# Group 0's chunk sums: made whole on GpSimd and VectorE instead of in part on TensorE

## The chip, the cores and the metric

One core of a Trainium2 chip runs the whole program. The metric is the time of one execution in microseconds, taken on the device; the median of the runs is compared. A core has four computing engines, each with its own instruction queue that is worked off in order: TensorE (matrix products, results into PSUM), VectorE, ScalarE and GpSimd. A fifth queue, SyncE, issues the transfers here. Engines wait for each other by semaphores only.

## The reference, cut to what matters

The program is one decoder layer: cross attention (8 sequences of 224 queries over 750 keys, width 512, 16 heads of 32) with a residual, and then a gated feed-forward part whose weights and inputs are quantised in blocks of 16. The change is in the softmax of the attention alone:

```python
scores = jnp.einsum('bhqd,bhkd->bhqk', qh, kh) / jnp.sqrt(jnp.float32(D_K))
probs = jax.nn.softmax(scores, axis=-1)
ctx = jnp.einsum('bhqk,bhkd->bhqd', probs, vh)
```

The kernel keeps the exponentials undivided, multiplies them by V, and computes beside that the sum of the exponentials over the 750 keys, by which the product is divided later.

## The kernel before, in words

The function `attend` runs over 8 batches, and in each over 4 groups of 4 heads. The 750 keys are 6 chunks (NCH) of 125, and lie on the partitions; the 224 queries (SQ) lie along the free dimension. So the exponentials of a head, `probs[:, h, :]`, are 125 partitions by 6 x 224 columns. ScalarE makes them in 3 pairs of chunks, 448 columns at a time (line 857), from scores that TensorE has just made (line 1039).

A sum over the keys is a sum over 6 chunks and over 125 partitions. The sum over partitions is TensorE's: a product with a matrix of ones (line 1172). The sum over chunks is partly made before that, into `half_sum`:

- In groups 1 to 3, 2 or 3 heads (POOL_HEADS) are summed by GpSimd in `full_sums`: chunks 0-1 plus 2-3 (line 768, 448 columns), plus chunks 4-5 (line 772), and the two halves of that added (line 775, 224 columns). The other heads (DVE_HEADS) are VectorE's, in `head_sums`, in the same three steps (lines 925, 930, 933). TensorE then sums one chunk per head.
- In group 0, GpSimd makes one addition per head for all four heads (`half_sums`, line 760: 672 columns, chunks 0-2 plus 3-5), and TensorE sums the three chunks that are left, in one accumulation. VectorE sums nothing.

The order of the work on each engine is written out by `unit_plan` and the loops over it; no scheduler moves anything. In group 0 every batch also quantises four weight items, one after each head, and each passes through three engines: scales on VectorE (lines 131, 134, 137, 139), ratios on GpSimd (line 147), magnitudes on ScalarE (line 154, queued behind the second exponential of a head), codes on VectorE (lines 161 and 164), values on GpSimd (line 172). In GpSimd's queue the order in group 0 is, for each head: the sum, the values of this item, the ratios of the next. After group 0, GpSimd splits the next batch's context (`ctx_lo`, line 753, four instructions), and then begins the sums of group 1.

At the end of a group TensorE multiplies the exponentials by V (line 1162), with three tiles of early scores for a later group's row maxima put in between (line 1018); VectorE reduces these tiles (line 911). There are two buffers for such tiles, so each tile waits for the reduction of the one before the last. Then come the waits for the sums and the sum matmuls (line 1172). In group 0 the products also wait for the last piece of V, which ScalarE copies (line 881) right behind the magnitudes of the fourth item. In VectorE's queue, the last head's sum stands at the end of a group: its first addition, one reduction of an early tile, the other two additions, and the other reductions.

Of the kernel before, what the change touches and what calls it, by code (L numbers as in the profile page):

```python
# [17 lines left out]
ALU = mybir.AluOpType  # L18
# [4 lines left out]
B, SQ, D = 8, 224, 512  # L23
# [470 lines left out]
def attend(nc, ctxT, bk, q_s, w_items, w_s, att_s, wk_hi, wk_lo, wv_hi, wv_lo, kstack, qstack,  # L494
# [9 lines left out]
    with ExitStack() as ctx:  # L504
        def sb(name, shape, dt=F32):
            return ctx.enter_context(nc.sbuf_tensor(name, shape, dt))
# [7 lines left out]
        bk_sb = sb("bk_sb", [P, G])  # L514
        v_sb = sb("v_sb", [CH, NCH, D])
        probs = sb("probs", [CH, HG, NCH * SQ])
        half_sum = sb("half_sum", [CH, HG, 3 * SQ])
        ones = sb("ones", [CH, DK])
        identity = sb("identity1", [P, P])
        mx, neg = sb("mx", [QT, 2 * HG]), sb("neg", [QT, 4 * HG])  # L520
# [38 lines left out]
        HALF = NCH // 2  # L559
        PAIRS = HG * HALF  # L560

        POOL_HEADS, DVE_HEADS = (HG, 2, 3, 3), (0, 2, 1, 1)
        K_DMAS, Q_DMAS, M_DMAS = 3 * HG, 3, 2
        AHEAD = 3
        FIRST_PIECES = 2 * AHEAD
# [27 lines left out]
        def dve_sums_count(b, g, h):  # L593

            return b * sum(DVE_HEADS) + (sum(DVE_HEADS[:g + 1]) - HG + h + 1)
# [145 lines left out]
        @block.gpsimd  # L741
        def _(pool):
            pool.memset(ones[:, :], 1.0).then_inc(const_ready, 1)
            pool.wait_ge(const_ready, 1)
            pool.memset(zeros[:, :], 0.0).then_inc(const_ready, 1)
            pool.wait_ge(const_ready, 2)
            make_identity(pool, identity, const_ready, 2)

            def split_ctx(b):

                for c in (0, 2) if isinstance(b, int) and b == 0 else range(KC):
                    pool.wait_ge(ctx_hi_ready, b * KC + (c + 1))
                    nc.gpsimd.tensor_tensor(ctx_lo[:, c, :], ctx_raw[:, c, :],  # L753
                                            ctx_hi[:, c, :].bitcast(F32), ALU.subtract
                                            ).then_inc(ctx_lo_ready, 1)

            def half_sums(b, h):

                pool.wait_ge(probs_ready, b * (G * PAIRS) + (HALF * h + HALF))
                nc.gpsimd.tensor_tensor(half_sum[:, h, :], probs[:, h, 0:3 * SQ],  # L760
                                        probs[:, h, 3 * SQ:6 * SQ], ALU.add).then_inc(sums_ready, 1)

            def full_sums(b, g, h):

                n = 2 * (b * sum(POOL_HEADS[1:]) + (sum(POOL_HEADS[1:g]) + h))
                two = half_sum[:, h, 0:2 * SQ]
                pool.wait_ge(probs_ready, b * (G * PAIRS) + (PAIRS * g + HALF * h + 2))
                nc.gpsimd.tensor_tensor(two, probs[:, h, 0:2 * SQ], probs[:, h, 2 * SQ:4 * SQ], ALU.add  # L768
                                        ).then_inc(pool_added, 1)
                pool.wait_ge(probs_ready, b * (G * PAIRS) + (PAIRS * g + HALF * h + HALF))  # L770
                pool.wait_ge(pool_added, n + 1)
                nc.gpsimd.tensor_tensor(two, two, probs[:, h, 4 * SQ:6 * SQ], ALU.add  # L772
                                        ).then_inc(pool_added, 1)
                pool.wait_ge(pool_added, n + 2)
                nc.gpsimd.tensor_tensor(half_sum[:, h, 0:SQ], half_sum[:, h, 0:SQ],
                                        half_sum[:, h, SQ:2 * SQ], ALU.add).then_inc(sums_ready, 1)

            pool.wait_ge(const_ready, 4)
            split_ctx(0)

            def batch(b, last):
                quant.ratios(pool, b * W_BATCH, 0, wt[:, 0, :], 512)
                wait(pool, pv_done, b * G)
                for h in range(HG):
                    half_sums(b, h)
                    quant.values(pool, b * W_BATCH + h, h % 2, wt[:, h, :], 512)
                    if h + 1 < W_BATCH:
                        quant.ratios(pool, b * W_BATCH + (h + 1), (h + 1) % 2, wt[:, h + 1, :], 512)
                if not last:
                    split_ctx(b + 1)  # L790
                for g in range(1, G):
                    pool.wait_ge(pv_done, b * G + g)
                    for h in range(POOL_HEADS[g]):
                        full_sums(b, g, h)
                if last:
                    scale_att(nc, pool, 0, att_lo, att_r, att_in, r_in, att_scaled)

            batches(pool.Fori, batch)
# [98 lines left out]
        def _(dve):  # L897
# [20 lines left out]
            def head_sums(b, g, h, part):  # L918

                n = 2 * (b * sum(DVE_HEADS) + (sum(DVE_HEADS[:g + 1]) - HG + h))  # L920
                two = half_sum[:, h, 0:2 * SQ]
                if part == 0:
                    dve.wait_ge(pv_done, b * G + g)
                    dve.wait_ge(probs_ready, b * (G * PAIRS) + (PAIRS * g + HALF * h + 2))
                    nc.vector.tensor_tensor(two, probs[:, h, 0:2 * SQ], probs[:, h, 2 * SQ:4 * SQ], ALU.add
                                            ).then_inc(dve_added, 1)
                else:
                    dve.wait_ge(probs_ready, b * (G * PAIRS) + (PAIRS * g + HALF * h + HALF))
                    dve.wait_ge(dve_added, n + 1)
                    nc.vector.tensor_tensor(two, two, probs[:, h, 4 * SQ:6 * SQ], ALU.add  # L930
                                            ).then_inc(dve_added, 1)
                    dve.wait_ge(dve_added, n + 2)
                    nc.vector.tensor_tensor(half_sum[:, h, 0:SQ], half_sum[:, h, 0:SQ],
                                            half_sum[:, h, SQ:2 * SQ], ALU.add).then_inc(dve_sums_ready, 1)
# [38 lines left out]
            def batch(b, last):  # L973
                for g in range(G):
                    plan, pieces = plans[g, last]
                    if g == 0:
                        dve.wait_ge(items_loaded, b * 16 + 16)
                        quant.scales(dve, b * W_BATCH, 0, wt[:, 0, :], 512)
                    if last and g == 2:

                        dve.wait_ge(sums_in, 16)
                        nc.vector.reciprocal(recips[:, :], recips[:, :]).then_inc(recips_ready, 1)
                    for op, *at in plan:
                        if op == "max":
                            maximum(b * G + (g + 1), *at)
                            if at == [HG - 1, 1]:
                                negate(b * G + (g + 1))
                        elif op == "fill":
                            n, kind, k, quarter = at
                            if kind == "K" and quarter == KC - 1:  # L990
                                k_lo((g + AHEAD) % G, side(g, n, last), k,
                                     b * (2 * G) + (2 * (g + AHEAD) + k + 1))
                        elif op == "head" and g == 0:
                            h = at[0]
                            quant.codes(dve, b * W_BATCH + h, wt[:, h, :], 512)
                            if h + 1 < W_BATCH:
                                quant.scales(dve, b * W_BATCH + (h + 1), (h + 1) % 2, wt[:, h + 1, :], 512)
                        elif op == "head" and POOL_HEADS[g] <= at[0] < HG - 1:
                            for part in range(2):
                                head_sums(b, g, at[0], part)  # L1000

                    for part in range(2):
                        if g > 0:
                            head_sums(b, g, HG - 1, part)
                        if has_early(g, last):
                            early_maxima(b * G + (g + 2), (range(1), range(1, EARLY))[part])

# [3 lines left out]
        def _(pe):  # L1011
# [88 lines left out]
            def batch(b, last):  # L1100
                for g in range(G):
# [62 lines left out]
                                             probs[:, h, c * SQ:(c + 1) * SQ],  # L1164
                                             start=(c == 0), stop=(c == NCH - 1))
                    pe.wait_ge(sums_ready, sums_count(b, g, POOL_HEADS[g] - 1))
                    if g > 0:
                        pe.wait_ge(dve_sums_ready, dve_sums_count(b, g, HG - 1))
                    chunks = 1 if g > 0 else HALF
                    for c in range(chunks):  # L1170
                        for h in range(HG):
                            last_mm = nc.tensor.matmul(side_banks[bank][h * DK:(h + 1) * DK, SQ:2 * SQ],  # L1172
                                                       ones[:, :], half_sum[:, h, c * SQ:(c + 1) * SQ],
                                                       start=(c == 0), stop=(c == chunks - 1))
                    last_mm.then_inc(pv_done, 1)

            batches(pe.Fori, batch)
# [566 lines left out]
```

## Time and profile before

| | |
|---|---|
| time of the kernel before, median of 3 runs | 1148.36 us (1144.7 to 1148.79) |
| time of the profiled execution | 1149.01 us |
| its span, first to last instruction | 1147.2 us |
| TensorE busy | 1057.7 us, 92% |
| VectorE busy | 810.9 us, 71% |
| GpSimd busy | 533.6 us, 47% |
| ScalarE busy | 516.0 us, 45% |
| mean granted clock of TensorE, share of full speed | 0.976 |

The busy shares are averages over the whole program; the attention's eight batches lie between about 110 and 725 us, and are looked at one by one. In the rows, PE is TensorE, PEld its weight loads, DVE VectorE, ACT ScalarE, POOL GpSimd. An instruction that has been issued but must wait for a port counts as busy, so a duration above the usual one is itself a sign of waiting.

### The profile page before, as it was taken

How to read it: one execution, taken by the hardware profiler on the slowest of the kernel's cores; microseconds unless marked ns; L12 is line 12 of the kernel's file. 1: busy time of each engine (PE TensorE's matmuls, PEld its weight loads, DVE VectorE, ACT ScalarE, POOL GpSimd, SP SyncE). 2: the span in 40 equal slices, each digit the busy share in tenths (PEclk: the TensorE clock that was granted, in tenths of full speed). 3: DMA queues.
4: the chain of work that ended last, by engine and by line, in shares of the span. 5: the costliest groups of instructions: out<-in, count | busy, mean ns of one | idle time of the engine just before them, and what ended most of it. 6: DMA issues, size and time to landing. Idle time of an engine off the chain costs nothing. (4 is left out here: it accounts for less than half of the span.)

```text
span 1147.2 us, 21074 instructions
## 1 busy us (share of the span) xinstructions
PE 1057.7 (92%) x7004; PEld 862.6 (75%) x7004; DVE 810.9 (71%) x1232; ACT 516.0 (45%) x964; POOL 533.6 (47%) x435
## 2 busy tenths in 40 slices
PE   5977999999999999999999998387999999999997
PEld 5876777678677787776777775266888888888885
DVE  6946687778787876877777776589666666666643
ACT  3432554554645645545556445354333333333321
POOL 4011755754656647547657456425343334333311
PEclk9988999999999999999999999699999999999998
DMA  8566265264453562543535517611111122211000
GB/s 281 182 185 172 49 174 142 79 167 111 115 162 96 169 163 76 159 119 93 163 97 146 153 36 261 216 42 47 55 56 59 61 67 69 67 63 55 28 19 27
DMA packets 93213, 128.48 MB, mean 112 GB/s; under 512 B 13680, under 2 KB 52976, under 8 KB 93168
## 3 DMA queue, kind: packets, MB, share of 16 engines
q1 hardware_dynamic: 93168, 127.90, 38.7%
q8 instruction: 26, 0.43, 0.2%
q14 instruction: 19, 0.16, 0.0%
HBM read 63.53 MB, written 27.23 MB: 79 GB/s over the span
## 5 line engine op out<-in xcount | busy, mean ns | idle before, releaser
L911 DVE TENSOR_REDUCE mx<-max_banks 112x1 f32<-112x752 f32 x256 | 236.1, 935 | 65.5 <-PE max_banks L1018 63.7
L857 ACT ACTIVATE probs<-score_bank 125x448 f32<-125x448 f32 x384 | 203.3, 542 | 85.9 <-PE score_bank L1039 81.1
L1018 PE MATMUL max_banks<-kstack,qstack 96*112 96x376 f32 x512 | 144.2, 363 | 14.7 <-DVE mx L911 11.4
L1039 PE MATMUL score_bank<-qstack,kstack 98*125 98x224 f32 x768 | 152.8, 287 | 2.7 <-DMA qstack<-mrow 1.5
L1039 PEld LDWEIGHTS score_bank<-qstack,kstack 98*125 98x125 f32 x768 | 131.3, 190 | 22.8 <-ACT probs L857 7.9
L95 PE MATMUL gu_banks<-w_hi,yT_hi 128*128 128x512 f32 (+1 forms) x336 | 126.0, 375 | 3.8 <-DVE raw_buf L1508 3.8
L97 PE MATMUL gu_banks<-w_hi,yT_lo 128*128 128x512 f32 (+1 forms) x336 | 124.7, 371 | 0.0
L1018 PEld LDWEIGHTS max_banks<-kstack,qstack 96*112 96x112 f32 x512 | 75.8, 178 | 63.1 <-issue 35.5
L768 POOL TENSOR_TENSOR half_sum<-probs 125x448 f32<-125x448 f32 x64 | 73.5, 1149 | 103.0 <-ACT probs L857 103.0
L1162 PE MATMUL side_bank<-probs,v_sb 125*32 125x224 f32 x1536 | 99.9, 366 | 10.1 <-ACT v_sb L881 10.1
L760 POOL TENSOR_TENSOR half_sum<-probs 125x672 f32<-125x672 f32 x32 | 57.4, 1793 | 97.5 <-ACT probs L857 97.5
L147 POOL TENSOR_TENSOR code_h<-raw_buf,ninv_h 128x1408 f32<-128x1408 f32 x14 | 37.8, 2698 | 126.9 <-DVE ninv_h L139 126.9
L95 PE MATMUL side_bank<-ctx_hi,early_w 128*128 128x376 f32 (+1 forms) x256 | 88.3, 345 | 6.9 <-POOL ctx_lo L753 6.8
L96 PE MATMUL gu_banks<-early_w,yT_hi 128*128 128x512 f32 x224 | 87.1, 389 | 0.0
L96 PE MATMUL side_bank<-ctx_lo,early_w 128*128 128x376 f32 (+1 forms) x256 | 86.5, 338 | 0.0
L97 PE MATMUL side_bank<-ctx_hi,early_w 128*128 128x376 f32 (+1 forms) x256 | 86.4, 338 | 0.0
L772 POOL TENSOR_TENSOR half_sum<-half_sum,probs 125x448 f32<-125x448 f32 x64 | 74.8, 1169 | 6.1
L95 PE MATMUL side_bank<-early_w,ctx_hi 128*125 128x512 f32 x192 | 76.2, 397 | 0.0
L147 POOL TENSOR_TENSOR code_w<-wt,ninv_w 128x512 f32<-128x512 f32 x33 | 35.1, 1063 | 88.2 <-DVE ninv_w L139 84.7
L97 PE MATMUL side_bank<-early_w,ctx_lo 128*125 128x512 f32 x192 | 75.7, 395 | 0.0
L96 PE MATMUL side_bank<-early_w,ctx_hi 128*125 128x512 f32 x192 | 75.7, 394 | 0.0
L819 ACT ACTIVATE att<-side_bank 128x448 f32<-128x448 f32 x32 | 17.4, 545 | 128.9 <-PE side_bank L1172 128.9
(134 smaller groups left out, 2422.4 us busy)
## 6 DMA issues: line engine op xcount, KB each, us to landing
kstack<-kT_hi SPq DMA_DIRECT2D x256, 93.8 KB, 2.2
raw_buf<-ctxT SPq DMA_DIRECT2D x8, 1500.0 KB, 7.2
kstack<-kT_lo SPq DMA_DIRECT2D x128, 93.8 KB, 2.2
qstack<-q_s SPq DMA_DIRECT2D x96, 112.0 KB, 2.3
w_s<-w_T SPq DMA_DIRECT2D x33, 256.0 KB, 2.2
wt<-w_items SPq DMA_DIRECT2D x8, 1024.0 KB, 5.7
early_w<-w_s SPq DMA_DIRECT2D x4, 1024.0 KB, 8.1
late_lo<-w_s SPq DMA_DIRECT2D x5, 768.0 KB, 7.3
```

The source lines that it names most:

```text
L95: nc.tensor.matmul(out, w_hi, m_hi, start=start and first, stop=False)
L96: nc.tensor.matmul(out, w_hi, m_lo, start=False, stop=False)
L97: ins = nc.tensor.matmul(out, w_lo, m_hi, start=False, stop=stop and last)
L147: self.nc.gpsimd.tensor_tensor(by_block(self.code[:, 0:width]), by_block(src), self.wide(self.ninv, slot, width // BLK), ALU.mult).then_in ...
L760: nc.gpsimd.tensor_tensor(half_sum[:, h, :], probs[:, h, 0:3 * SQ], probs[:, h, 3 * SQ:6 * SQ], ALU.add).then_inc(sums_ready, 1)
L768: nc.gpsimd.tensor_tensor(two, probs[:, h, 0:2 * SQ], probs[:, h, 2 * SQ:4 * SQ], ALU.add).then_inc(pool_added, 1)
L772: nc.gpsimd.tensor_tensor(two, two, probs[:, h, 4 * SQ:6 * SQ], ALU.add).then_inc(pool_added, 1)
L857: nc.scalar.activation(probs[:, h, 2 * cp * SQ:2 * (cp + 1) * SQ], score_banks[(HALF * h + cp) % 2][0:CH, 0:2 * SQ], ACT.Exp, scale=SCORE_ ...
L911: nc.vector.reduce_max(mx[:, 2 * h + t:2 * h + t + 1], max_banks[0:QT, t, :, 0:KH], AX.XY).then_inc(max_ready, 1)
L1018: last = nc.tensor.matmul(max_banks[0:QT, t, s, 0:KH], qstack[0:96, g, h, t * QT:(t + 1) * QT], kstack[0:96, g, h, k0:k0 + KH], start=True ...
L1039: last = nc.tensor.matmul(score_banks[(HALF * h + cp) % 2][0:CH, k * SQ:(k + 1) * SQ], kstack[0:STACK, g, h, c * CH:(c + 1) * CH], qstack[ ...
L1162: nc.tensor.matmul(side_banks[bank][h * DK:(h + 1) * DK, 0:SQ], v_sb[:, c, g * P + h * DK:g * P + (h + 1) * DK], probs[:, h, c * SQ:(c + 1 ...
```

## The change

Group 0 is summed as the other groups are. GpSimd's `half_sums` goes; its `full_sums` is called for heads 0 to 2 of group 0, at the place in its queue where `half_sums` stood. Head 3 of group 0 becomes VectorE's, in `head_sums`, at the end of group 0 in its queue. TensorE sums one chunk per head in every group and waits for VectorE's sum in group 0 as well. `half_sum` is a third smaller.

```diff
-        half_sum = sb("half_sum", [CH, HG, 3 * SQ])
+        half_sum = sb("half_sum", [CH, HG, 2 * SQ])
...
-        POOL_HEADS, DVE_HEADS = (HG, 2, 3, 3), (0, 2, 1, 1)
+        POOL_HEADS, DVE_HEADS = (3, 2, 3, 3), (1, 2, 1, 1)
...
-            def half_sums(b, h):
-
-                pool.wait_ge(probs_ready, b * (G * PAIRS) + (HALF * h + HALF))
-                nc.gpsimd.tensor_tensor(half_sum[:, h, :], probs[:, h, 0:3 * SQ],
-                                        probs[:, h, 3 * SQ:6 * SQ], ALU.add).then_inc(sums_ready, 1)
...
                 for h in range(HG):
-                    half_sums(b, h)
+                    if h < POOL_HEADS[0]:
+                        full_sums(b, 0, h)
                     quant.values(pool, b * W_BATCH + h, h % 2, wt[:, h, :], 512)
...
                 if part == 0:
-                    dve.wait_ge(pv_done, b * G + g)
+                    wait(dve, pv_done, b * G + g)
...
                     for part in range(2):
-                        if g > 0:
-                            head_sums(b, g, HG - 1, part)
+                        head_sums(b, g, HG - 1, part)
...
-                    if g > 0:
-                        pe.wait_ge(dve_sums_ready, dve_sums_count(b, g, HG - 1))
-                    chunks = 1 if g > 0 else HALF
-                    for c in range(chunks):
-                        for h in range(HG):
-                            last_mm = nc.tensor.matmul(side_banks[bank][h * DK:(h + 1) * DK, SQ:2 * SQ],
-                                                       ones[:, :], half_sum[:, h, c * SQ:(c + 1) * SQ],
-                                                       start=(c == 0), stop=(c == chunks - 1))
+                    pe.wait_ge(dve_sums_ready, dve_sums_count(b, g, HG - 1))
+                    for h in range(HG):
+                        last_mm = nc.tensor.matmul(side_banks[bank][h * DK:(h + 1) * DK, SQ:2 * SQ],
+                                                   ones[:, :], half_sum[:, h, 0:SQ], start=True, stop=True)
```

## Rows read from the trace of the kernel before

**Rows 1.** Table by stretch, third batch: length, busy time by engine, clock, DMA.
```profile
268.80:346.80 78.00, 75.27 (x591) 59.03 (x590) 59.93 (x85) 41.98 (x83) 46.81 (x40) 1.00 0.49 131
```
In Rows 1 the columns are PE, PEld, DVE, ACT and POOL, each with its instructions, then the clock, the DMA share and GB/s.

**Rows 2.** Waits, 100 to 740 us: who waited for whom, total, times, longest.
```profile
ACT wt L154 <- POOL code_w L147: 9.3, 8, 1.2
...
PE side_bank L1162 <- ACT v_sb L881: 10.1, 8, 1.3
...
PE max_banks L1018 <- DVE mx L911: 9.2, 18, 0.9
```

**Rows 3.** Timeline of TensorE, end of group 0: start, length, what, idle before.
```profile
288.61 0.58 PE L1162 MATMUL side_bank<-probs,v_sb 125*32 125x224 f32 x8 [1.26 <-ACT v_sb L881]
...
292.88 1.32 PE L1172 MATMUL side_bank<-half_sum,ones 125*32 125x224 f32 x24
294.13 0.60 PE L1018 MATMUL max_banks<-kstack,qstack 96*112 96x376 f32 x2
```

**Rows 4.** Timeline of TensorE, end of group 1.
```profile
308.28 0.60 PE L1018 MATMUL max_banks<-kstack,qstack 96*112 96x376 f32 x2 [0.91 <-DVE mx L911]
...
309.33 0.59 PE L1172 MATMUL side_bank<-half_sum,ones 125*32 125x224 f32 x8
310.09 0.60 PE L1018 MATMUL max_banks<-kstack,qstack 96*112 96x376 f32 x2 [0.17 <-DVE mx L911]
```

**Rows 5.** All instructions on half_sum: count, ns smallest/median/largest, first and last start.
```profile
L768 POOL TENSOR_TENSOR half_sum<-probs x64: 1129/1150/1162, 142.6 to 717.7; 125x448 f32<-125x448 f32 x64
...
L775 POOL TENSOR_TENSOR half_sum<-half_sum x64: 657/676/932, 145.1 to 720.4; 125x224 f32<-125x224 f32 x64
L760 POOL TENSOR_TENSOR half_sum<-probs x32: 1634/1730/2070, 112.8 to 678.3; 125x672 f32<-125x672 f32 x32
L925 DVE TENSOR_TENSOR half_sum<-probs x32: 607/884/1571, 147.0 to 717.8; 125x448 f32<-125x448 f32 x32
...
L933 DVE TENSOR_TENSOR half_sum<-half_sum x32: 391/392/737, 149.1 to 720.8; 125x224 f32<-125x224 f32 x32
```

**Rows 6.** Timeline of ScalarE, heads 2 and 3 of group 0.
```profile
281.09 0.54 ACT L857 ACTIVATE probs<-score_bank 125x448 f32<-125x448 f32 x1
...
282.41 0.54 ACT L857 ACTIVATE probs<-score_bank 125x448 f32<-125x448 f32 x1 [0.27 <-PE score_bank L1039]
...
287.36 0.63 ACT L154 ACTIVATE wt<-code_w 128x512 f32<-128x512 f32 x1 [1.16 <-POOL code_w L147]
```

**Rows 7.** Timeline of GpSimd, from head 2 of group 0 on.
```profile
283.03 2.07 POOL L760 TENSOR_TENSOR half_sum<-probs 125x672 f32<-125x672 f32 x1 [4.13 <-ACT probs L857]
285.06 1.06 POOL L172 TENSOR_TENSOR wt<-code_w,scale_w 128x512 f32<-128x512 f32 x1
286.26 1.06 POOL L147 TENSOR_TENSOR code_w<-wt,ninv_w 128x512 f32<-128x512 f32 x1
...
291.91 7.06 POOL L753 TENSOR_TENSOR ctx_lo<-raw_buf,ctx_hi 128x750 fp32r<-128x750 f32 x4
```

**Rows 8.** Timeline of VectorE, heads 2 and 3 of group 0.
```profile
282.18 0.69 DVE L161 SCALAR_TENSOR_TENSOR code_w<-wt,code_w 128x512 f32<-128x512 f32 x1 [1.62 <-ACT wt L154]
...
284.23 0.91 DVE L134 TENSOR_SCALAR scale_w<-bmax_w 128x32 f32<-128x32 f32 x1
...
285.56 0.60 DVE L139 TENSOR_SCALAR ninv_w<-inv_w 128x32 f32<-128x32 f32 x1
...
288.75 0.69 DVE L164 SCALAR_TENSOR_TENSOR code_w<-wt,code_w 128x512 f32<-128x512 f32 x1
```

**Rows 9.** Timeline of VectorE, end of group 1.
```profile
302.16 1.03 DVE L941 TENSOR_TENSOR neg<-zeros,mx 112x8 fp32r<-112x8 f32 x1
303.23 0.17 DVE L944 SCALAR_TENSOR_TENSOR neg<-mx,neg 112x8 f32<-112x8 f32 x1
303.34 1.56 DVE L925 TENSOR_TENSOR half_sum<-probs 125x448 f32<-125x448 f32 x1
...
307.30 0.93 DVE L911 TENSOR_REDUCE mx<-max_banks 112x1 f32<-112x752 f32 x1
```

More of the change, by code:

```diff
@@ L755, in split_ctx @@
                                             ).then_inc(ctx_lo_ready, 1)
-            def half_sums(b, h):
-                pool.wait_ge(probs_ready, b * (G * PAIRS) + (HALF * h + HALF))
-                nc.gpsimd.tensor_tensor(half_sum[:, h, :], probs[:, h, 0:3 * SQ],
-                                        probs[:, h, 3 * SQ:6 * SQ], ALU.add).then_inc(sums_ready, 1)
             def full_sums(b, g, h):
-                n = 2 * (b * sum(POOL_HEADS[1:]) + (sum(POOL_HEADS[1:g]) + h))
+                n = 2 * (b * sum(POOL_HEADS) + (sum(POOL_HEADS[:g]) + h))
                 two = half_sum[:, h, 0:2 * SQ]
```

## The prediction, made before the changed kernel ran

> **What bounds the kernel now.** I read the busy shares first, then the table by stretch, the waits, and last the timelines of one batch, the third (268.8 to 346.8 us); the attention runs over eight batches and batches two to seven repeat it nearly to the tick. In it TensorE is busy 75.27 of 78.00 us at full clock, GpSimd 46.81, VectorE 59.93 [rows 1]. TensorE takes its work in a fixed order, so a batch lasts as long as TensorE's own work plus its few waits. The largest is for ScalarE's copy of the last piece of V: 10.1 us in 8 times, once per batch, where group 0 turns to its products. Behind it, ScalarE waited 9.3 us, 8 times, for GpSimd's L147. Next come waits for VectorE's maxima, 9.2 us in 18 times [rows 2]. So group 0's end hangs on a chain through four engines: exponentials of head 2 (ScalarE), sums, values and ratios (GpSimd), L154 and the copy of V (ScalarE), products (TensorE). The change edits that chain.
>
> **TensorE's part.** In group 0 the 24 sum matmuls begin at 292.88 and the next group's first maximum at 294.13, 1.25 us later [rows 3]; in group 1, where there are 8, they begin at 309.33, the next maximum at 310.09, and that one had waited 0.17 us: 0.59 without it, which is also the busy time of the 8 [rows 4]. That is 0.66 by the difference, or 0.73 by busy time (1.32 less 0.59). The column tiles run four abreast, so the 16 instructions gone are four steps of some 0.19, 0.76. I take 0.76, 6.1 us in eight batches; the low end is 5.3. All of it is real only if the sums are there when TensorE comes to them.
>
> **GpSimd's part.** Per batch four L760 (median 1.73, smallest 1.63) go; three heads get two adds of 448 columns and one of 224 (L768 1.15, L775 0.68, the second wide add has L768's shape) [rows 5]. With 0.08 for a hand-over by semaphore (the exponential's end at 282.95 to L760's start at 283.03 [rows 6, 7]), a head is 3.1 us. The first add needs only the second pair of probabilities, so it can lie in the 4.13 us for which GpSimd waited ahead of head 2 [rows 7]. What is left behind the last pair is 1.15 + 0.08 + 0.68 = 1.91, against 2.07 for L760 there. On that alone the chain is no later: the cheap end, 0.
>
> But GpSimd and VectorE block each other. L134, a small operation that alone takes about 0.17 like L944, took 0.91: issued at 284.23, it ended at 285.14, just behind L760's end at 285.10; L139 took 0.60 and ended at 286.16, behind L172's end at 286.12 [rows 7 to 9]. The other way, L760 took 2.07 for 1.63 while L164 (282.91 to 283.60) ran. So one of them at a time works, first come first served; the next effectively starts some 0.14 before the other's recorded end.
>
> The Trainium skill says so in "SBUF — State Buffer", section "SBUF: two separate sides": VectorE with two SBUF inputs and GpSimd take an exclusive lock for the whole instruction, and the loser fully blocks; the section on the bandwidth-pool intuition adds about 115 ns behind the end. The trace agrees on the exclusion, but not on that tail: here the next one gains 0.14 by the records. With the tail, the four hand-overs of the ledger below would cost about 0.25 each more, an estimate of 1.0 per batch and of 8 us in all, 1159 us; the ledger goes by the rows.
>
> **Ledger of head 2**, with the rows' clock [rows 6 to 8]. Probabilities 2 end at 281.63 and 3 at 282.95 [rows 6]. GpSimd's first add: 281.71 to 282.85. VectorE's L161, issued at 282.18 as now [rows 8], is blocked: from 282.71 to 283.40. GpSimd's second add waits for it: from 283.26 to 284.40. L164 (0.69, issued 283.43) waits in turn: from 284.26 to 284.95. The last add: 284.81 to 285.47. L172 follows at 285.43 to 286.49, where it was 285.06 to 286.12. L134 is issued 0.63 behind L164's end, as now (283.60 to 284.23), at 285.58: 0.15 too late, so it sits behind L172 to 286.53. Then 0.42 to L139's issue as now (285.14 to 285.56), 0.18 for it, 0.10 to GpSimd: L147 starts at 287.22 instead of 286.26. **+0.96 us** on the chain, on ScalarE's L154, and on TensorE's wait (1.26 becomes 2.2). If L134 got in ahead of L172, the chain would be about 0.38 late; ends 0 and 0.96, I take 0.96, the ledger's own order. Heads 0 and 1 get later too (0.6 and 1.0), but the magnitudes of head 2 follow its second exponential at 281.5 and absorb that.
>
> **VectorE's part, and what is late next.** Head 3's three adds (0.61 alone, up to 1.57, each wide; 0.39 the narrow one [rows 5]) come behind L164 of head 3 (ended 289.44, now 290.40). The first, 290.34 to 290.95, goes ahead of GpSimd's L172 (issued 290.50, then 290.81 to 291.87). The early maximum queued behind it runs 290.87 to 291.81, the second add at 291.74 to 292.35, 0.1 ahead of GpSimd's first ctx_lo subtraction. That one (7.06 for four, 1.77 each [rows 7]) then runs 292.21 to 293.99, and the narrow add, issued 292.38, is behind it until 294.24. TensorE comes to the sum matmuls at 293.84 (292.88 plus 0.96), so it waits at least 0.4; the maximum queued behind the add ends at 295.10, and TensorE's maximum three, which needs it, starts at 295.15 against 294.13 now: **+1.02 us** per batch at the start of group 1. The saved 0.76 is eaten there. If the add were not blocked, this would be +0.2.
>
> **What comes back in group 1.** Head 3's sum has left GpSimd, and its L172 no longer waits behind it, so the four subtractions end at 299.37, only 0.40 later than now while TensorE is 1.02 later: GpSimd is about 0.64 earlier by TensorE's clock. In group 1 now, L941 took 1.03 and L925 1.56 because GpSimd's adds were in their way; that row ends in L911 at 307.30 and in TensorE's waits of 0.91 and 0.17 [rows 4, 9]. With GpSimd 0.64 earlier, L941 ends at 302.54 (303.19), L925 at 304.21 (304.90), the early maximum at 307.53 (308.23), and TensorE's maximum that waited last starts at 309.40 (310.09): 0.69 back. Ends 0 and 0.69; I take 0.69.
>
> Nothing else bears weight: the wait on pv_done in the added VectorE adds was met a batch before; no DMA is added or moved; ScalarE's guards for group 1's exponentials are met long before, and the DMAs of the maxima row shift with the chain.
>
> **Sum.** 1.02 less 0.69 is 0.33 a batch; seven such are 2.3 us. The last batch has no ctx_lo subtraction, so its narrow add is on time: 0.96 less 0.76, 0.2. Together +2.5. The profiled execution took 1149.01 us (span 1147.2), 0.65 above the median of 1148.36; 1151.5 on its footing, 1151 on the median's. What this kernel's measurement can tell from no change is about 0.5%, 5.7 us, 0.72 a batch.
>
> **Rivals.**
> *The covers hold* (0.16): GpSimd's first add lies in its idle time and the chain is no later, VectorE's adds are in time, all 0.76 stays: 1142; with group 1's 0.69 as well, 1138. For it: 4.13 us of idle, 1.91 against 2.07. Against it: L134's 0.91 and L139's 0.60.
> *L134 slips in* (part of the forecast's case): 0.38 late instead of 0.96, the sum is -0.25 a batch: 1147.
> *Group 1 gives nothing back* (0.14): its waits move along with TensorE instead: 1.02 in seven batches, 7.3 us, 1156. For it: GpSimd's adds there also wait for probabilities, which are TensorE-paced.
> *VectorE's second add loses the race* (0.16): if the first ctx_lo subtraction gets ahead of it, the narrow add falls behind a second one, 1.77 more per batch, 12 us in seven: 1163. It decides where the add is issued 0.1 us later than worked out; for it, that margin; against it, both are timed from the same instruction, VectorE's first add.
>
> **How the numbers follow.** The forecast's case, with L134 slipping in, has 0.54 and by itself reaches from 1146 to 1154. The range goes to 1143 and to 1161: it leaves out half of the covers-hold case and most of the lost race. Faster by over 0.5% is the covers case and little else, 0.17; slower is group 1's and the lost race, 0.30; within, 0.53.
>
> **What would show it.** After: 8 sum matmuls in each group 0; TensorE's wait ahead of its first products there near 2.2 us instead of 1.26, L154 of head 3 waiting about 2.1 for GpSimd; L161 and L164 of head 2 near 1.2 and 1.5 us; L933 of group 0 near 1.9 us behind a ctx_lo subtraction, and the sum matmuls waiting for it; group 1's wait for the maxima down from 0.91 to 0.2. If TensorE's first wait stays at 1.26, or group 0's wide adds on VectorE show no blocking, the forecast is wrong on the fast side; two ctx_lo subtractions between VectorE's second and third add mean the slow side.

## The result, and the profile after

The changed kernel took 1158.85 us (median of 4 runs, 1155.77 to 1159.57), the kernel before 1148.57 (4 runs): ratio 1.0082, 95% interval 1.0065 to 1.0100. It is slower by 10.3 us where +2.5 was forecast (by 9.25 against the 1149.60 of the fifteen runs of the kernel before that were timed beside the first experiments). The profiled execution is the fastest of the four: 1155.77 us, span 1154.0 against 1147.2. One execution of the experiment with GpSimd's heads alone, 1174.66 us at a mean clock of 0.948 against 0.965 to 0.970 in its other three, was in a slower state and is left out of its median.

The chain through head 2 went as the ledger had it. GpSimd and VectorE of the changed kernel, third batch, in order of time (start, length, what); its clock runs 0.44 us behind that of [rows 6 to 8] here (the first exponential starts at 281.53, not 281.09):

```profile
282.14 1.15 POOL L762 TENSOR_TENSOR half_sum<-probs 125x448 f32<-125x448 f32 x1 [1.68 <-ACT probs L852]
283.57 1.28 POOL L766 TENSOR_TENSOR half_sum<-half_sum,probs 125x448 f32<-125x448 f32 x1 [0.28 <-ACT probs L852]
284.93 1.00 POOL L769 TENSOR_TENSOR half_sum<-half_sum 125x224 f32<-125x224 f32 x1
285.89 1.06 POOL L172 TENSOR_TENSOR wt<-code_w,scale_w 128x512 f32<-128x512 f32 x1
287.67 1.06 POOL L147 TENSOR_TENSOR code_w<-wt,ninv_w 128x512 f32<-128x512 f32 x1 [0.72 <-DVE ninv_w L139]
...
292.25 7.57 POOL L753 TENSOR_TENSOR ctx_lo<-raw_buf,ctx_hi 128x750 fp32r<-128x750 f32 x4
```

```profile
282.62 1.23 DVE L161 SCALAR_TENSOR_TENSOR code_w<-wt,code_w 128x512 f32<-128x512 f32 x1 [1.62 <-ACT wt L154]
283.88 1.52 DVE L164 SCALAR_TENSOR_TENSOR code_w<-wt,code_w 128x512 f32<-128x512 f32 x1
...
286.03 0.96 DVE L134 TENSOR_SCALAR scale_w<-bmax_w 128x32 f32<-128x32 f32 x1
...
290.76 0.62 DVE L920 TENSOR_TENSOR half_sum<-probs 125x448 f32<-125x448 f32 x1
...
292.14 0.63 DVE L925 TENSOR_TENSOR half_sum<-half_sum,probs 125x448 f32<-125x448 f32 x1
292.81 1.85 DVE L928 TENSOR_TENSOR half_sum<-half_sum 125x224 f32<-125x224 f32 x1
```

The two engines take turns, one instruction at a time: L161 ends at 283.85, GpSimd's second add at 284.85, L164 at 285.40, the third add at 285.93. L134, issued at 286.03, is 0.14 behind L172's issue and sits out L172, so L147 starts at 287.67, 0.97 later by the shifted clock than in [rows 7]. L928, a narrow add of 0.39 alone, takes 1.85 behind a ctx_lo subtraction.

What TensorE and ScalarE make of it (waits of the whole attention: who waited for whom, total, times, longest; compare [rows 2]):

```profile
ACT wt L154 <- POOL code_w L147: 21.8, 16, 2.1
...
PE side_bank L1156 <- ACT v_sb L876: 17.7, 8, 2.2
...
PE max_banks L1012 <- DVE mx L906: 5.3, 18, 1.4
```

TensorE's first wait went from 10.1 to 17.7 us in 8 times, 2.2 each; the waits for maxima fell from 9.2 to 5.3. Both are in the forecast. What is not is what TensorE did next. Its timeline, third batch:

```profile
290.00 0.58 PE L1156 MATMUL side_bank<-probs,v_sb 125*32 125x224 f32 x8 [2.22 <-ACT v_sb L876]
...
291.05 1.70 PE L1156 MATMUL side_bank<-probs,v_sb 125*32 125x224 f32 x16
...
295.86 0.56 PE L1163 MATMUL side_bank<-half_sum,ones 125*32 125x224 f32 x8
296.35 0.60 PE L1012 MATMUL max_banks<-kstack,qstack 96*112 96x376 f32 x2
...
311.34 0.59 PE L1012 MATMUL max_banks<-kstack,qstack 96*112 96x376 f32 x2 [0.26 <-DVE mx L906]
```

From the first product to the first sum matmul it needed 5.86 us, against 4.27 before (288.61 to 292.88 [rows 3]), for the same products; 16 of them took 1.70, where the same 16 took 0.96 before:

```profile
289.65 0.96 PE L1162 MATMUL side_bank<-probs,v_sb 125*32 125x224 f32 x16
```

The table by stretch (length, busy PE, PEld, DVE, ACT, POOL, then the clock) names the reason, first for the changed kernel (the whole stretch, then its slow part), and last for the same work before:

```profile
290.00:296.30 6.30, 6.30 (x62) 2.77 (x62) 6.18 (x8) 3.31 (x6) 5.38 (x4) 0.73 0.39 91
291.20:294.50 3.30, 3.30 (x30) 1.48 (x29) 3.27 (x4) 2.11 (x3) 3.30 (x3) 0.50 0.38 90
```

```profile
288.60:294.10 5.50, 5.50 (x78) 2.75 (x78) 3.63 (x5) 3.31 (x6) 4.99 (x4) 1.00 0.34 80
```

A mean of 0.73 is a time at 1.2 GHz inside a stretch otherwise at 2.4: the trace has half clock for 3.4 us from 291.1, 1.1 us after TensorE took up work again behind 2.2 us of waiting. It has such a fall in group 0 of batches one to six (in the sixth for 6.8 us), none in group 0 of the seventh and the eighth, behind the same wait. The falls began 1.4, 1.3, 1.1, 1.0, 0.8 and 0.6 us after the wait, from batch to batch. The seventh shows the forecast's case undisturbed:

```profile
606.27 0.59 PE L1156 MATMUL side_bank<-probs,v_sb 125*32 125x224 f32 x8 [2.22 <-ACT v_sb L876]
...
611.00 0.59 PE L1163 MATMUL side_bank<-half_sum,ones 125*32 125x224 f32 x8 [0.27 <-DVE half_sum L928]
611.85 0.60 PE L1012 MATMUL max_banks<-kstack,qstack 96*112 96x376 f32 x2 [0.27 <-DVE mx L906]
```

Group 1 starts 1.02 us late there, as forecast: 0.96 by the wait, and 0.06 more from the first product to the maximum that waited (606.27 to 611.85, 5.58 us, against 5.52 before [rows 3]). At the end of group 1 TensorE's wait for the maxima, in the seventh batch before and after:

```profile
619.63 0.59 PE L1018 MATMUL max_banks<-kstack,qstack 96*112 96x376 f32 x2 [0.87 <-DVE mx L911]
```

```profile
625.41 0.60 PE L1012 MATMUL max_banks<-kstack,qstack 96*112 96x376 f32 x2 [0.31 <-DVE mx L906]
```

Measured from group 3's sum matmuls to those of the next batch, the seventh took 78.24 us (from 577.70) against 77.83 before: +0.41, forecast +0.33. Batches three to five, with the fall, took 0.81 to 0.87 more than before, the sixth 2.4, the last 2.6. The second, with a fall too, took 0.27 less: before, it was 1.1 us longer than its neighbours (78.97), for a reason that was not looked for.

### The profile page after: what moved, and what is told of

The parts are those of the page before. It is cut to its first block and busy times, and to the rows that moved or that the text cites. A ratio compares the mean times of both kernels' runs of the same rounds, so it can differ in the third digit from the quotient of the medians.

```text
span 1154.0 us, 20989 instructions
## 1 busy us (share of the span) xinstructions
PE 1064.2 (92%) x6876; PEld 863.7 (75%) x6876; DVE 825.6 (72%) x1256; ACT 514.6 (45%) x964; POOL 563.4 (49%) x475
## 5 line engine op out<-in xcount | busy, mean ns | idle before, releaser
L762 POOL TENSOR_TENSOR half_sum<-probs 125x448 f32<-125x448 f32 x88 | 101.5, 1153 | 143.0 <-ACT probs L852 142.9
L1012 PE MATMUL max_banks<-kstack,qstack 96*112 96x376 f32 x512 | 147.7, 371 | 10.3 <-DVE mx L906 7.5
L1156 PE MATMUL side_bank<-probs,v_sb 125*32 125x224 f32 x1536 | 108.7, 393 | 17.7 <-ACT v_sb L876 17.7
L766 POOL TENSOR_TENSOR half_sum<-half_sum,probs 125x448 f32<-125x448 f32 x88 | 108.1, 1228 | 19.8 <-ACT probs L852 13.7
L147 POOL TENSOR_TENSOR code_h<-raw_buf,ninv_h 128x1408 f32<-128x1408 f32 x14 | 37.8, 2698 | 125.7 <-DVE ninv_h L139 125.7
L1156 PEld LDWEIGHTS side_bank<-probs,v_sb 125*32 125x32 f32 x1536 | 40.7, 117 | 59.4 <-issue 46.1
L147 POOL TENSOR_TENSOR code_w<-wt,ninv_w 128x512 f32<-128x512 f32 x33 | 34.9, 1059 | 93.5 <-DVE ninv_w L139 91.5
```

What stands on the lines that cost most here:

```text
L147: self.nc.gpsimd.tensor_tensor(by_block(self.code[:, 0:width]), by_block(src), self.wide(self.ninv, slot, width // BLK), ALU.mult).then_in ...
L1012: last = nc.tensor.matmul(max_banks[0:QT, t, s, 0:KH], qstack[0:96, g, h, t * QT:(t + 1) * QT], kstack[0:96, g, h, k0:k0 + KH], start=True ...
L1156: nc.tensor.matmul(side_banks[bank][h * DK:(h + 1) * DK, 0:SQ], v_sb[:, c, g * P + h * DK:g * P + (h + 1) * DK], probs[:, h, c * SQ:(c + 1 ...
```

## The experiments

Each was timed beside the kernel before; ratios are to that, with their 95% intervals. A time per batch is taken from group 3's sum matmuls to the next batch's, as above.

**VectorE's head alone.** The changed kernel, with heads 0 to 2 of group 0 as before.

```diff
                     if h < POOL_HEADS[0]:
-                        full_sums(b, 0, h)
+                        half_sums(b, h)
...
+                    for c in range(HALF):
+                        for h in range(HG):
+                            chunks = HALF if g == 0 and h < POOL_HEADS[0] else 1
```

> Head 3 of group 0 is VectorE's as in the changed kernel; heads 0 to 2 keep GpSimd's one addition, and TensorE sums three chunks of these. Theory C (the longer chain through head 2 makes TensorE wait 2.2 us, and in the products behind that wait its granted clock is half for 3.4 us): the chain is as before, TensorE's wait at the turn to the products stays at 1.26 us, the clock is full there, and the time is within 4 us of the kernel before (1145 to 1152). Rival D (what costs is VectorE's narrow add behind a ctx_lo subtraction): it is still there, TensorE waits 0.6 us or more for it, and the time is 4 to 10 us above the kernel before.

1145.49 us, ratio 0.9968 (0.9957 to 0.9980): faster than both kernels. Waits of TensorE:

```profile
PE side_bank L1162 <- ACT v_sb L882: 10.0, 8, 1.3
...
PE max_banks L1018 <- DVE mx L912: 3.3, 11, 0.7
PE side_bank L1172 <- DVE half_sum L934: 2.0, 7, 0.4
```

The first wait is back at 1.26 and the clock full there. VectorE's narrow add is still blocked (1.87 us in the fourth batch), but costs TensorE 0.3 a batch only (2.0 us in 7 times), and group 1 gives back more than that: a batch takes 77.4 us against 77.8.

**GpSimd's heads alone.** Heads 0 to 2 with three adds on GpSimd, head 3 as before, no VectorE add in group 0.

```diff
-                    if h < POOL_HEADS[0]:
-                        full_sums(b, 0, h)
+                    if h < HG - 1:
+                        full_sums(b, 0, h)
+                    else:
+                        half_sums(b, h)
```

> Heads 0 to 2 of group 0 get GpSimd's three additions as in the changed kernel; head 3 keeps the one addition on GpSimd, VectorE sums nothing in group 0, and TensorE sums three chunks of head 3 alone. Theory C: TensorE's wait is 2.2 us, the clock falls to half behind it in most batches, nothing hides that now, and a batch is 0.96 plus about 1.6 us longer: 1164 to 1170. Rival W (the longer wait alone, the clock costs nothing): 0.96 a batch, about 1156. Rival D: no VectorE add in group 0, so within 3 us of the kernel before.

1157.49 us (three runs), 1.0061 (1.0039 to 1.0083). TensorE's first wait is 2.2 us in every batch:

```profile
PE side_bank L1165 <- ACT v_sb L884: 17.8, 8, 2.2
```

So this half of the change carries the loss, and VectorE's head does not. The time is nearer rival W's 1156 than theory C's 1164 to 1170: most of this loss is the wait itself (a batch without a fall takes 78.8 us, 0.95 more than before). The clock fell behind five of the eight waits only, and the next run but one shows that a fall costs less than its 1.6 us.

**The wait filled.** The changed kernel with products put into TensorE's first wait; their result is overwritten.

```diff
                     wait(pe, *left[bank])
+                    if g == 0 and not last:
+                        for _ in range(6):
+                            nc.tensor.matmul(side_banks[bank][:, :], wk_hi[:, 0, 0:P], wv_hi[:, 0, :],
+                                             start=True, stop=True)
```

> The changed kernel, with six products of 512 columns (about 1.4 us, into the bank that the products overwrite) put into TensorE's queue ahead of its wait in group 0; all other instructions are the same. Theory C: the idle time falls to about 0.8 us, the clock stays full in the products, VectorE's narrow add becomes what TensorE waits for (0.3 to 0.6 us), and the time falls by 0.5 us or more a batch, to 1151 to 1155. Rival W: the end of the wait and all behind it are as they were: 1158 to 1160.

1152.99 us, 1.0032 (1.0021 to 1.0043). The timeline and the stretch, third batch:

```profile
286.21 0.46 PE L1033 MATMUL score_bank<-qstack,kstack 98*125 98x224 f32 x2
286.50 1.56 PE L1143 MATMUL side_bank<-early_w 128*128 128x512 f32 x6
288.89 0.58 PE L1160 MATMUL side_bank<-probs,v_sb 125*32 125x224 f32 x8 [0.83 <-ACT v_sb L876]
...
293.62 0.59 PE L1167 MATMUL side_bank<-half_sum,ones 125*32 125x224 f32 x8 [0.27 <-DVE half_sum L928]
```

```profile
288.20:294.30 6.10, 5.05 (x62) 2.12 (x62) 5.93 (x7) 3.99 (x8) 4.50 (x3) 1.00 0.30 70
```

From the end of the last scores (286.67) to the first product it is still 2.22 us, as ScalarE's copy is as late as it was; yet the products run at full clock, and VectorE's add becomes what TensorE waits for. Batches two to seven take 78.27 to 78.32 us, as the undisturbed seventh of the changed kernel does (78.24). In the last batch the wait was left open, and the clock fell there. The medians of the changed kernel and of this one differ by 5.9 us (the ratios by 0.005, their intervals do not meet): that is the clock's share. What is left is 3.4 us above its own base of 1149.6, by the ratio's interval 2.4 to 4.9, which the ledger's +2.5 fits.

**The kernel before, made late.** One more GpSimd addition (368 columns, result overwritten) ahead of head 2's sum.

```diff
+                    if h == 2:
+                        pool.wait_ge(probs_ready, b * (G * PAIRS) + (HALF * h + HALF))
+                        nc.gpsimd.tensor_tensor(half_sum[:, HG - 1, 0:368], probs[:, h, 0:368],
+                                                probs[:, h, 3 * SQ:3 * SQ + 368], ALU.add)
                     half_sums(b, h)
```

> The kernel before, with one more GpSimd addition of 368 columns (0.95 us) ahead of head 2's sum in group 0 whose result is overwritten. Theory C: TensorE's wait grows from 1.26 to about 2.2 us and the clock falls to half behind it: 0.95 plus 1.6 us a batch, 1164 to 1170. Rival W: 0.95 a batch alone, about 1156.

1159.79 us, 1.0106 (1.0067 to 1.0144). Nothing of the change is in it, and it costs as much, but not by the same sum: nothing comes back here, so the wait itself is most of it. Two stretches of it, from TensorE's wait into the products of the third and the fourth batch:

```profile
290.90:297.00 6.10, 4.63 (x44) 1.94 (x44) 2.95 (x4) 4.55 (x8) 4.32 (x4) 0.72 0.21 48
369.60:375.50 5.90, 4.00 (x50) 1.94 (x54) 3.29 (x5) 4.55 (x8) 4.12 (x4) 1.00 0.15 34
```

Both hold the same wait of 2.19 us. The clock fell in the one and not in the other (and behind four of the eight in all). So here a fall can be priced, in two steps:

```profile
292.37 0.98 PE L1166 MATMUL side_bank<-probs,v_sb 125*32 125x224 f32 x8 [2.19 <-ACT v_sb L885]
...
298.09 1.32 PE L1176 MATMUL side_bank<-half_sum,ones 125*32 125x224 f32 x24
```

```profile
371.50 0.58 PE L1166 MATMUL side_bank<-probs,v_sb 125*32 125x224 f32 x8 [2.19 <-ACT v_sb L885]
...
375.78 1.32 PE L1176 MATMUL side_bank<-half_sum,ones 125*32 125x224 f32 x24
```

From the first product to the first sum matmul it took 5.72 us with it and 4.28 without, 1.44 more; but the wait for the maximum at the end of group 1, 0.91 in the batch without, is gone in the batch with, and the whole batches took 79.11 and 78.75 us: 0.36 net. Without a fall a batch is 0.9 longer than before, which is the added wait. Theory C had the mechanism and took the gross price for the net one.

**One add on VectorE.** The kernel before, with head 3 of group 0 as a single VectorE addition of 672 columns.

```diff
+                if g == 0:
+                    if part == 0:
+                        wait(dve, pv_done, b * G)
+                        dve.wait_ge(probs_ready, b * (G * PAIRS) + (HALF * h + HALF))
+                        nc.vector.tensor_tensor(half_sum[:, h, :], probs[:, h, 0:3 * SQ],
+                                                probs[:, h, 3 * SQ:6 * SQ], ALU.add).then_inc(dve_sums_ready, 1)
+                    return
```

> The kernel before, with head 3 of group 0 moved to VectorE as one addition of 672 columns; TensorE sums three chunks of every head as before. Theory G (what the change has of good is that GpSimd has one head less ahead of its ctx_lo subtractions, so that group 1's sums no longer hold up VectorE): GpSimd begins the subtractions 1.3 us earlier by TensorE's clock, TensorE's wait for VectorE's maximum at the end of group 1 falls from 0.91 to near 0, TensorE's wait for the sums of group 0 is gone, 0.8 to 1.1 us a batch less than before: 1140 to 1144. Rival M (the gain of the run with the VectorE head came from the fewer sum matmuls): none here, 1148 to 1151.

1144.54 us, 0.9956 (0.9940 to 0.9972). TensorE's work is what it was, so the gain is GpSimd's relief, not the fewer matmuls: GpSimd begins the subtractions 0.8 us earlier in the batch (1.3 was expected), TensorE's wait at the end of group 1 falls from 0.91 to 0.11 us, and a batch takes 77.04 us, 0.8 less. The time is just above theory G's 1140 to 1144; the last batch took 73.6 us, 1.8 more than before, which was not followed up.

**The same, values first.** In GpSimd's queue of group 0, the values and the next ratios ahead of the sum.

```diff
-                    half_sums(b, h)
                     quant.values(pool, b * W_BATCH + h, h % 2, wt[:, h, :], 512)
                     if h + 1 < W_BATCH:
                         quant.ratios(pool, b * W_BATCH + (h + 1), (h + 1) % 2, wt[:, h + 1, :], 512)
+                    if h < POOL_HEADS[0]:
+                        half_sums(b, h)
```

> As the run with VectorE's one addition, and in GpSimd's queue in group 0 the values and the next ratios stand ahead of the head's sum. Theory G with the chain of head 2: the ratios of item 3 no longer wait for head 2's sum, TensorE's first wait falls from 1.26 to about 0.5 us, 0.6 to 0.8 us a batch less than the other: 1135 to 1139. Rival: the wait moves, because head 2's sum now blocks the codes of item 3 on VectorE and the ctx_lo subtractions begin no earlier; then no better than the other run, 1140 to 1144.

1143.12 us, 0.9945 (0.9929 to 0.9962): the fastest version here, but not told apart from the run above. Its waits show why the rival was right:

```profile
PE max_banks L1025 <- DVE mx L912: 9.4, 18, 0.8
...
PE side_bank L1169 <- ACT v_sb L882: 3.6, 8, 0.5
```

The first wait fell from 1.26 to 0.46, and what it gave came back as a wait of 0.83 at the end of group 1 (fourth batch): TensorE is earlier, GpSimd's subtractions are not.

**The changed kernel, values first.** The same reordering, with `full_sums`.

> The changed kernel with the values and the next ratios ahead of the head's sum in GpSimd's queue in group 0; nothing else. Theory C: the chain through head 2 is short, TensorE's first wait is about 0.5 us and the clock is full there; VectorE's narrow add still sits behind a ctx_lo subtraction, so TensorE waits some 2 us for the sums: 1147 to 1152 if the clock holds in that wait, about 1156 if it falls. Rival D (VectorE's late add is what costs): no better than the changed kernel, 1157 to 1160.

1153.76 us, 1.0053 (1.0033 to 1.0073). The first wait is 0.46, and now VectorE's narrow add decides:

```profile
PE side_bank L1163 <- DVE half_sum L928: 9.3, 7, 1.4
```

That is 1.3 a batch, where about 2 was expected. The clock fell there in five of the seven batches, though this wait is hardly longer than the 1.26 of the kernel before, where it did not.

**The kernel before, values first.**

> The kernel before with the values and the next ratios ahead of the head's sum in GpSimd's queue in group 0. TensorE's first wait falls from 1.26 to about 0.5 us; GpSimd's four sums then end later by TensorE's clock, so the ctx_lo subtractions and group 1's sums are 0.7 us later and give most of it back: 1145 to 1150. Rival (the first wait is worth its full length): 1142 to 1144.

1146.19 us, 0.9985 (0.9968 to 1.0001). The first wait fell by 0.8, a batch by 0.2 only: TensorE then waits 0.37 for ctx_lo and 0.76 for maxima in group 1 (fourth batch).

**Subtractions behind the sum.** The changed kernel, values first, where GpSimd waits for VectorE's sum before ctx_lo.

```diff
                 if not last:
+                    pool.wait_ge(dve_sums_ready, dve_sums_count(b, 0, HG - 1))
                     split_ctx(b + 1)
```

> The changed kernel with the values first, as in the run before, and GpSimd's ctx_lo subtractions begin only when VectorE's sum of group 0 is ready. Theory P (VectorE's narrow add of 0.39 us takes 1.85 because a GpSimd subtraction holds the port that they share): the add is back at 0.39 us, TensorE's wait for the sums falls from 1.3 us to below 0.3, the clock stays full behind it, and the time falls by 3 us or more, to 1145 to 1150, although the subtractions start 0.6 us or more later and group 1 gives some back. Rival: the add is late for another reason, and the delayed subtractions only add to the time: 1154 to 1158.

1152.04 us, 1.0026 (1.0010 to 1.0042), between the two figures. VectorE's narrow add in the fourth batch, without the wait and with it:

```profile
370.39 1.85 DVE L928 TENSOR_TENSOR half_sum<-half_sum 125x224 f32<-125x224 f32 x1
```

```profile
371.85 0.39 DVE L929 TENSOR_TENSOR half_sum<-half_sum 125x224 f32<-125x224 f32 x1
```

So it is GpSimd's subtraction that held the add up, and TensorE's wait for the sums is gone, in all but one batch (0.2 us). The clock stayed full behind group 0's products and sums in every batch. But the later subtractions cost TensorE 0.33 and 0.40 for ctx_lo and 0.78 at the end of group 1: a batch still takes 78.3 us, and by the intervals the time is not told apart from the 1.0053 without the wait for the sum.

## Why the prediction was right or wrong

- **The chain, +0.96: right**, by order and size: L161 1.23 us and L164 1.52 (forecast 1.2 and 1.5), L147 0.97 late, TensorE's wait 2.22 (forecast 2.2). The GpSimd heads alone carry it. So the other estimate of the prediction, a tail of 0.25 us at each of four hand-overs, does not hold; that its 1159 us is the time measured is chance.
- **VectorE's narrow add, behind one subtraction: right**, 1.85 us (1.9); the second add won its race as worked out. That GpSimd's subtraction is the cause is shown by putting the subtractions behind the sum.
- **TensorE's saving, 0.76: right in the part that could be seen**, eaten as forecast. In the batch without a fall, TensorE still waits 0.27 for the add.
- **Group 1 gives back 0.69: right in the main.** In the undisturbed seventh batch it gave back 0.61 (1.02 late at its start, 0.41 over the batch): the first wait fell from 0.87 to 0.31, the second rose from 0.17 to 0.27.
- **Full clock in the products: wrong, and this is the step that failed.** The forecast read "at full clock" from the batches before and kept it for a batch whose wait is 0.96 us longer. It costs 5.9 us of the 10.3, by the medians with the wait open and filled. In the profiled execution, which is 3 us faster than the median, it is about 4 up to the end of the sixth batch, by that batch's end with the wait open and filled (577.70 and 573.43): 0.4 net in each of batches two to five, 2.0 in the sixth. The ledger's +0.33 a batch measured +0.41 where the clock held.
- **The last batch, +0.2: too small**, +2.6 in the profiled execution. TensorE waits 1.42 us there for the maximum behind VectorE's reciprocal; the half clock of 10.2 us, which the kernel before has too, begins 52 us into the batch instead of 61, and 3.4 us more follow at 724.6. It was not taken apart.
- **The time:** that 1158.85 lies in the range is luck. The range reached that far for rivals that did not come about: the lost race (1163), but the race was won, and a group 1 that gives nothing back (1156), but it did. Of the clock there was no term. "Within 0.5%" was held likeliest, and slower by over 0.5%, which came, had 0.30.

Open: which waits of TensorE bring the clock down. Equal waits of 2.2 us did so six times in eight, five, or four, by kernel; a wait of 1.3 for the sums five times in seven; one of 1.26 for V never, in three kernels. In the changed kernel the fall came earlier behind the wait from batch to batch, and then not at all, so the length of the wait is not all that counts; what else does was not tested.

## What to carry to other kernels

A longer wait of TensorE can cost more than its length: where a change lengthens one, price the work behind it at full clock and at half, and give the second a chance of its own. Before work is moved to GpSimd beside VectorE, write down in which order their instructions are issued, as one had to wait for the other wherever both added here; starting an add early in idle time can make the chain later, where it puts GpSimd's next add between two dependent VectorE instructions (so by the order of the rows here, L161, the second add, L164; no run changed this order alone). And what relieves a queue may be a part of the change only: here one head moved from GpSimd to VectorE was worth 4 us (ratio 0.9968), and with the rest of the edit the ratio went to 1.0082.

## What the runs showed of the hardware that was not expected

TensorE's granted clock fell to 1.2 GHz for 3.4 us (6.8 in some batches) behind a wait of 2.2 us, though TensorE was 92% busy over the span. In the changed kernel the fall began 0.6 to 1.4 us after work was taken up again; over this kernel, the one made late and the one with GpSimd's heads alone, it began from 0.2 us before to 1.8 us after. Filling 1.56 us of this wait with products that nobody reads kept it at 2.4 GHz in those batches and made the kernel 5.9 us faster. A GpSimd instruction and a VectorE addition or small scaling did not run at the same time in any stretch looked at: a VectorE add of 0.39 us took 1.85 behind a subtraction of 1.8, and was back at 0.39 with the subtraction out of the way.
